# Moving normalisations and one turn-back inside a fused early-fusion attention loop

## The chip, the cores and the metric

The kernel runs on one NeuronCore of a Trainium2 chip. The metric is the device time of one launch in microseconds. The core has five engines that run their own instruction streams and meet only at semaphores: PE (TensorE, matrix products and transposes into the eight PSUM banks), DVE (VectorE), ACT (ScalarE), POOL (GpSimd) and SP (SyncE, which here issues the transfers). Every wait in this kernel is written by hand.

## The reference

Thirty-two items are computed. Each is a sequence of 159 tokens of width 192: 82 image tokens (patch embedding and layer norm) and 77 text tokens (five GPT layers). Behind the concatenation stands the joint stage, which the change touches:

```python
h = h + attn(layernorm(h))      # 12 heads in 4 groups, relative positions
h = h + ffn(layernorm(h))       # 192 -> 768, GELU, 768 -> 192

# attn(query), per item:
q, k, v = grouped_proj(query, Wq) * SCALE, grouped_proj(query, Wk, bk), grouped_proj(query, Wv, bv)
content_score = einsum('bind,bjnd->bnij', q + r_w_bias * SCALE, k)
pos_score = rel_shift_gather(einsum('bind,tnd->bnit', q + r_r_bias * SCALE, r_head), s, shift=1)
attn_prob = softmax(content_score + pos_score, axis=-1)
attn_out = (attn_prob @ v).reshape(b, s, D_MODEL) @ Wo + bo
return layer_norm(query + attn_out, gamma, beta)
```

All arithmetic is fp32.

## The kernel before

The first part (text layers, embeddings) ends near 1310 us. It is left as it is. The joint stage is one loop, written out once per engine, `for u in steps`, with u from -5 to 31. Iteration u works on several items at once: PE computes the content scores of item u (`content`, lines 1290 to 1314), keys and values of item u+1, the positional scores of item u+2 (`position_pair`, three pairs of banks, line 1354), and for item u-1 the transposes of the probabilities (`transposes`, lines 1391 to 1403) and the weighted values (`weighted`). DVE adds the positional scores to the content scores and takes the minimum per row (`add_positions`, L1802, 15 calls per item: three for the left-over rows, then three for each bank 0 to 3). ACT exponentiates (L864) and sums. DVE inverts the sums (`denominators`, L1864), and POOL multiplies the probabilities by them (`normalise`, L712, three times, then `normalise_left`, L718 and L720).

Four items form a group of 636 rows, cut into five tiles of 128 rows (the last has 124). Work per tile is placed by tables, keyed by u mod 4; an entry (lag, j) means tile j of group u // 4 + lag:

- `FRONT_AT`: the tile's first layer norm is turned for the projections (`turn`, L1430, bank 4, after DVE's L1936).
- `WO_AT`: the output projection (`project_tile`, L1466). In the next iteration DVE adds the residual (L1818) and takes the statistics and multiplies (`attention_norm`: L1809, L1812, L1826), while POOL forms the inverse root and finishes the norm (its own `attention_norm`: L692, L694, L703, L706).
- `BACK_AT`: the second layer norm. DVE takes statistics (`hidden_statistics`), POOL the root (`inverse_root`), DVE scales (`hidden_norm`, L1874, into `x4`), PE turns the tile back (`turn_back`, L1437 and L1438), ACT copies it into `x4T` (`turned_back`, L881). The first tile of an iteration uses bank 5, a second one bank 4.
- `HIDDEN_AT` and `DOWN_J_AT`: the feed-forward part. Even iterations (u mod 4 = 0 or 2) have three up-projections (`up`, L1447 and L1450) with GELU on ACT (L891), odd ones have the down-projections (`down_tile`, L1458).

In an even iteration ACT loads the GELU table in the middle and does the item's last six exponentials at the very end; in an odd iteration all exponentials are done in the middle. `free4` and `free5` are the lists of waits that PE takes before it writes bank 4 or 5; `backs` counts the turn-backs issued so far, of both banks, and `xn_ok` counts ACT's copies of them.

Of the kernel before, what the change touches and what calls it, by code (L numbers as in the profile page):

```python
# [91 lines left out]
FRONT_AT = {0: ((1, 0), (1, 1)), 1: ((1, 2),), 2: ((1, 3),), 3: ((1, 4),)}  # L92
BACK_AT = {0: ((-1, 1),), 1: ((-1, 2),), 2: ((-1, 3), (-1, 4)), 3: ((0, 0),)}
WO_AT = {0: ((-1, 2),), 1: ((-1, 3), (-1, 4)), 2: ((0, 0),), 3: ((0, 1),)}
# [19 lines left out]
def early_fusion(nc, patches, ids, pos_ids, mask, tok_emb, pos_emb, w_a, w_b, w_c, w_c2, rows, w_rel, w_prep,  # L114
                 w_tok, w_v, w_o, w_fc, w_out, r_joint, consts, out_rows, h_in, pos_scratch):
    ctx = ExitStack()
    with ctx:
# [449 lines left out]
        def _(pool):  # L567
# [154 lines left out]

            for u in steps:
                for k in jobs(WO_AT, u - 1):
                    attention_norm(k)
                if is_item(u - 1):
                    normalise(u - 1, 0)
                for k in jobs(BACK_AT, u):
                    inverse_root(rs4, mv4, rows_of(k), k, EPS, mv4_ok, ve4_ok, rs4_ok, x4_ok)
                if is_item(u - 1):  # L730
                    normalise(u - 1, 1)
                    normalise(u - 1, 2)
                    normalise_left(u - 1)
                for k in jobs(FRONT_AT, u + 1):
                    m = rows_of(k)
                    inverse_root(rsx, mvx, m, k, EPS, mvx_ok, vex_ok, rsx_ok, xq_ok)
                for k in jobs(FRONT_AT, u + 1):
                    m = rows_of(k)
                    need(pool, xq_ok, k, 1)
                    nc.gpsimd.tensor_tensor(hc[0:m, k % RH, :], hc[0:m, k % RH, :], jrow[0:m, 3, :], ALU.add).then_inc(hb_j.sem, 1)  # L740

            def hidden_root(k):
                inverse_root(rs4, mv4, rows_of(k), k, EPS, mv4_ok, ve4_ok, rs4_ok, x4_ok)

            for hh in range(3):
                normalise(B - 1, hh)
            normalise_left(B - 1)
            attention_norm(LK + 1)
# [240 lines left out]
        def _(pe):  # L989
# [266 lines left out]
            pe.wait_ge(pads.sem, 8)  # L1256
            fronts, backs, wos, downs, hiddens = 0, 0, 0, 0, 0

            lefts = 0
# [9 lines left out]
            def free4(u):  # L1269
# [3 lines left out]
                need(pe, xt_ok, fronts, 0)  # L1273
                need(pe, xn_ok, backs, 0)
                free_left()

            def free5(u):

                need(pe, vv_ok, done(u), 2)
                need(pe, xn_ok, backs, 0)  # L1280
                free_left()
# [8 lines left out]
            def content(n):  # L1290
# [3 lines left out]
                need(pe, xt_ok, fronts, 0)  # L1294
                need(pe, xn_ok, backs, 0)
                need(pe, tk_ok, n, 2)
# [172 lines left out]
            for u in steps:  # L1469
# [51 lines left out]
                for k in back[0:1]:  # L1521
                    free5(u)
                    need(pe, vv_ok, done(u + 1), 2)
                    turn_back(k, bank[5])
                    backs += 1
                for k in front[1:2]:
                    free4(u)
                    turn(k)
                    fronts += 1
                for k in back[1:2]:  # L1530
                    free4(u)
                    turn_back(k, bank[4])
                    backs += 1
                if hidden:
                    need(pe, gj_ok, hiddens, 0)
# [82 lines left out]
        def _(dve):  # L1618
# [258 lines left out]
            for u in steps:  # L1877
# [3 lines left out]
                if is_item(u):  # L1881
# [6 lines left out]
                    for g in range(2):  # L1888
                        need(dve, sm_ps, u, g + 1)
                        add_positions(u, bank[g], g, sm_sb)  # L1890
                if is_item(u - 1):
                    denominators(u - 1)
                for k in jobs(WO_AT, u - 1):
                    attention_norm(k)
                if is_item(u):
                    for g in range(2, 4):
                        need(dve, sm_ps, u, g + 1)
                        add_positions(u, bank[g], g, sm_sb)
                if is_item(u + 1):
                    n = u + 1  # L1900
# [30 lines left out]
                for k in jobs(FRONT_AT, u + 1):  # L1931
# [5 lines left out]
                                    mvx[0:m, k % 3, 0:1], rsx[0:m, k % 3:k % 3 + 1], ALU.subtract, ALU.mult).then_inc(xq_ok.sem, 1)  # L1937

            def project_norm(k, b):
                residual(k, b)  # L1940
                attention_norm(k)

            denominators(B - 1)
            project_norm(LK + 1, bank[7])
# [143 lines left out]
```

## Time and profile before

| | us |
|---|---|
| median of the runs (1997.05 to 1999.19) | 1997.85 |
| the profiled execution, its own time | 1998.28 |
| its span, first to last instruction | 1996.5 |
| PE busy in the span | 1860.9 (93%) |
| DVE, ACT, POOL busy | 1513.6, 1340.0, 1301.7 |
| joint loop, first content score to the end | 1333.1 to 1996.5 |

A page of the profile gives shares over the whole span, in which the text stage weighs most. For a change in the joint loop its timeline and its windows say more: which engine is busy throughout an iteration, and where it stands idle. A number in square brackets in a timeline row is the idle time just before the row, with what ended it. Matmul rows overlap, since they are pipelined; their start times are what to compare.

### The profile page before, as it was taken

How to read it: one execution, taken by the hardware profiler on the slowest of the kernel's cores; microseconds unless marked ns; L12 is line 12 of the kernel's file. 1: busy time of each engine (PE TensorE's matmuls, PEld its weight loads, DVE VectorE, ACT ScalarE, POOL GpSimd, SP SyncE). 2: the span in 40 equal slices, each digit the busy share in tenths (PEclk: the TensorE clock that was granted, in tenths of full speed). 3: DMA queues.
4: the chain of work that ended last, by engine and by line, in shares of the span. 5: the costliest groups of instructions: out<-in, count | busy, mean ns of one | idle time of the engine just before them, and what ended most of it. 6: DMA issues, size and time to landing. Idle time of an engine off the chain costs nothing.

```text
span 1996.5 us, 65819 instructions
## 1 busy us (share of the span) xinstructions
PE 1860.9 (93%) x24910; PEld 1389.1 (70%) x24910; DVE 1513.6 (76%) x3818; ACT 1340.0 (67%) x3002; POOL 1301.7 (65%) x1746
## 2 busy tenths in 40 slices
PE   5899999999999999999999998868899999999988
PEld 3677777777777777777777776635566666665666
DVE  3789898888898988998888987546666666666552
ACT  1386877777777777777777775036676667767752
POOL 4787778777777777877777877424545454545343
PEclk7799999999999999999999999879999999999999
DMA  6000000100001000100000001357655655565520
GB/s 225 10 12 2 2 3 2 54 2 2 2 3 54 2 2 3 54 2 2 3 2 4 12 10 42 98 149 193 159 150 141 165 142 146 137 168 128 151 57 19
DMA packets 99892, 125.63 MB, mean 63 GB/s; under 512 B 7373, under 2 KB 87515, under 8 KB 95185
## 3 DMA queue, kind: packets, MB, share of 16 engines
q1 hardware_dynamic: 98382, 118.96, 21.8%
q8 instruction: 204, 3.34, 0.7%
q0 software_dynamic: 1200, 2.46, 0.4%
q14 instruction: 106, 0.87, 0.1%
HBM read 66.88 MB, written 54.51 MB: 61 GB/s over the span
## 4 chain that ended last, share of the span: by engine, by line
PE 58%; DVE 22%; issue 12%; POOL 4%; ACT 2%; DMA 2%; SPq 0%; DVEq 0%; POOLq 0%; ACTq 0%
PE bank L1103 8%; PE bank L1180 5%; PE bank L1458 4%; DVE rden L1718 4%; PE bank L1015 4%; PE bank L1183 4%; DVE rden L1717 4%; PE bank L1062 3%; PE bank L1447 2%; PE bank L1391 2%; DVE ej L1802 2%; PE bank L1466 2%; PE bank L1354 2%; PE bank L1025 2%; PE bank L1312 2%
## 5 line engine op out<-in xcount | busy, mean ns | idle before, releaser
L600 POOL TENSOR_TENSOR sc<-sc,ext 77x924 f32<-77x924 f32 x160 | 316.8, 1980 | 40.1 <-DVE sc L1652 38.5
L821 ACT ACTIVATE pT<-bank 77x462 f32<-77x462 f32 x320 | 159.0, 546 | 167.6 <-PE bank L1025 167.1
L864 ACT ACTIVATE ej<-ej,mn 128x159 f32<-128x159 f32 x480 | 198.2, 418 | 47.5 <-DVE mn L1802 47.3
L1652 DVE TENSOR_TENSOR sc<-bank,cst 77x924 f32<-77x924 f32 x160 | 178.0, 1113 | 62.0 <-PE bank L1015 61.7
L1103 PE MATMUL bank<-wc,gel 128*128 128x192 f32 (+1 forms) x1200 | 215.8, 330 | 5.4 <-DVE k_last L1709 3.4
L1103 PEld LDWEIGHTS bank<-wc,gel 128*128 128x128 f32 (+1 forms) x1200 | 196.1, 187 | 14.8 <-issue 10.5
L605 POOL TENSOR_TENSOR sc<-sc,mx 77x924 f32<-77x924 f32 x80 | 138.6, 1732 | 82.9 <-DVE mx L1657 82.9
L1657 DVE TENSOR_REDUCE mx<-sc 77x12 f32<-77x924 f32 x160 | 175.9, 1099 | 0.3 <-POOL sc L600 0.2
L1025 PE MATMUL bank<-cst,sc 77*77 77x77 f32 x1920 | 162.9, 236 | 8.9 <-DVE sc L1652 8.9
L1025 PEld LDWEIGHTS bank<-cst,sc 77*77 77x77 f32 x1920 | 158.3, 151 | 17.7 <-issue 10.9
L815 ACT ACTIVATE sc<-sc 77x924 f32<-77x924 f32 x160 | 156.0, 975 | 1.3
L692 POOL TENSOR_SCALAR rs<-mv 128x1 f32<-128x1 f32 x80 | 24.5, 306 | 201.6 <-DVE mv L1812 200.8
L849 ACT ACT_TABLE_LOAD x115 | 147.5, 1283 | 2.1
L815 ACT ACT_TABLE_LOAD x114 | 146.3, 1283 | 2.0
L1180 PE MATMUL bank<-nT,wc 128*128 128x308 f32 x480 | 145.3, 425 | 0.7 <-issue 0.7
L1802 DVE CUSTOM_DVE_ANT_0 ej<-bank,pos_in 128x159 f32<-128x159 f32 x480 | 124.1, 318 | 26.6 <-PE bank L1300 25.5
L806 ACT ACTIVATE gel<-bank,wc 128x308 f32<-128x308 f32 x240 | 108.5, 500 | 32.2 <-PE bank L1183 30.0
L640 POOL TENSOR_TENSOR nb<-x,row 128x192 f32<-128x192 f32 (+1 forms) x100 | 72.4, 724 | 88.0 <-DVE r L1686 82.6
L712 POOL TENSOR_TENSOR ej<-ej,rd 128x512 f32<-128x512 f32 x96 | 99.0, 1046 | 12.9 <-DVE rd L1864 12.9
L1718 DVE RECIPROCAL rden<-bank 64x77 f32<-64x77 f32 x160 | 101.8, 637 | 5.0
L1062 PE MATMUL bank<-wa,hT 128*77 128x192 f32 x320 | 86.4, 352 | 20.0 <-DVE aT L1721 19.7
L1717 DVE RECIPROCAL rden<-bank 128x77 f32<-128x77 f32 x160 | 100.9, 630 | 2.5 <-PE bank L1054 2.4
(192 smaller groups left out, 5182.1 us busy)
## 6 DMA issues: line engine op xcount, KB each, us to landing
pos_scratch<-pos_out SPq DMA_DIRECT2D x128, 285.0 KB, 4.4
pos_in<-pos_scratch SPq DMA_DIRECT2D x32, 954.0 KB, 5.5
pos_scratch<-pos_left SPq DMA_DIRECT2D x64, 142.5 KB, 3.3
pos_in<-pos_scratch SPq DMA_DIRECT2D x32, 238.5 KB, 6.3
row<-in_rows SPq DMA_DIRECT2D x5, 672.0 KB, 5.2
pat<-in_patches SPq DMA_DIRECT2D x21, 153.0 KB
hc<-h_in SPq DMA_DIRECT2D x32, 96.0 KB
out<-yj SPq DMA_DIRECT2D x32, 96.0 KB
```

Source lines behind the costliest of these rows:

```text
L600: nc.gpsimd.tensor_tensor(sc[:, k, :, :], sc[:, k, :, :], e.broadcast_to([TXT, NH, TXT]), ALU.add).then_inc(biased.sem, 1)
L815: nc.scalar.activation(sc[:, k, :, :], sc[:, k, :, :], ACT.Exp).then_inc(expd.sem, 1)
L821: nc.scalar.activation(pT[:, 6 * half:6 * half + 6, :].rearrange("p h k -> p (h k)"), bank[half][0:TXT, 0:6 * TXT], ACT.Identity).then_inc ...
L864: nc.scalar.activation(e, e, ACT.Exp, bias=mn[:, p, k:k + 1], scale=-1.0, accum_out=dn[:, p, k:k + 1]).then_inc(ex_ok.sem, 1)
L1025: last = nc.tensor.transpose(bank[half][0:TXT, i * TXT:(i + 1) * TXT], sc[:, n % RING, 6 * half + i, :], ident[0:TXT, 0:TXT])
L1103: last = mm(bank[7][0:m, 0:D], gel[:, c, cols], wc2[:, l % 2, c * D:(c + 1) * D], start=(c == 0), stop=(c == MH - 1))
L1180: mm(bank[5 + k][:, 0:HT], wc[:, l % 2, m * 128:(m + 1) * 128], nT[:, k, cols], start=True, stop=False)
L1652: V.tensor_tensor(dst, src, msk, ALU.mult).then_inc(masked.sem, 1)
L1657: V.tensor_reduce(mx[:, k, :], sc[:, k, :, :], AX.X, ALU.max).then_inc(maxed.sem, 1)
L1717: V.reciprocal(rden[:, 0:TXT], pe_out[:, 2 * TXT:3 * TXT]).then_inc(rden_ok.sem, 1)
L1718: V.reciprocal(rden[64:128, TXT:2 * TXT], pe_out[0:64, TXT:2 * TXT]).then_inc(rden_ok.sem, 1)
L1802: V.tensor_tensor_reduce(ej[:, p, slot, 0:S], src[:, hh * S:(hh + 1) * S], pos_in[:, p, row_, :], 1.0, FMAX, ALU.add, ALU.min, mn[:, p, sl ...
```

## The change

Three edits, all in the joint loop, and no instruction more or less:

1. Odd items are inverted and normalised in their own iteration: `denominators(u)` at the end of DVE's iteration u, the four multiplications at the end of POOL's. Even items stay where they were, in the iteration behind their own.
2. Where an iteration has two attention norms (u mod 4 = 2), DVE does the second one behind the sums of banks 2 and 3, not ahead of them.
3. The last tile of a group is turned back in iterations with u mod 4 = 3, not 2. It comes first there (bank 5), and the next group's first tile, until now alone and in bank 5, comes second (bank 4). PE's waits for bank 4 and bank 5 now count only the turn-backs that went through that bank (`back4`, `back5`).

```diff
-BACK_AT = {0: ((-1, 1),), 1: ((-1, 2),), 2: ((-1, 3), (-1, 4)), 3: ((0, 0),)}
+BACK_AT = {0: ((-1, 1),), 1: ((-1, 2),), 2: ((-1, 3),), 3: ((-1, 4), (0, 0))}
@@ POOL
             for u in steps:
+                early = u % 2 == 0
                 for k in jobs(WO_AT, u - 1):
                     attention_norm(k)
-                if is_item(u - 1):
+                if is_item(u - 1) and not early:
                     normalise(u - 1, 0)
                 for k in jobs(BACK_AT, u):
                     inverse_root(rs4, mv4, rows_of(k), k, EPS, mv4_ok, ve4_ok, rs4_ok, x4_ok)
-                if is_item(u - 1):
+                if is_item(u - 1) and not early:
                     normalise(u - 1, 1)
                     normalise(u - 1, 2)
                     normalise_left(u - 1)
...
+                if is_item(u) and u % 2:
+                    for hh in range(3):
+                        normalise(u, hh)
+                    normalise_left(u)
...
-            for hh in range(3):
-                normalise(B - 1, hh)
-            normalise_left(B - 1)
@@ PE: free4(u) and content(n)
-                need(pe, xn_ok, backs, 0)
+                need(pe, xn_ok, back4, 0)
@@ PE: free5(u)
-                need(pe, xn_ok, backs, 0)
+                need(pe, xn_ok, back5, 0)
@@ PE: for k in back[0:1]
                     turn_back(k, bank[5])
                     backs += 1
+                    back5 = backs
@@ PE: for k in back[1:2]
                     turn_back(k, bank[4])
                     backs += 1
+                    back4 = backs
@@ DVE
-                if is_item(u - 1):
+                if is_item(u - 1) and u % 2:
                     denominators(u - 1)
-                for k in jobs(WO_AT, u - 1):
+                for k in jobs(WO_AT, u - 1)[0:1]:
                     attention_norm(k)
                 if is_item(u):
                     for g in range(2, 4):
                         need(dve, sm_ps, u, g + 1)
                         add_positions(u, bank[g], g, sm_sb)
+                for k in jobs(WO_AT, u - 1)[1:]:
+                    attention_norm(k)
...
+                if is_item(u) and u % 2:
+                    denominators(u)
...
-            denominators(B - 1)
```

The changed kernel has its lines 3 further down on PE, 5 to 7 on DVE and none to 1 on POOL.

DVE in u = 14 (u mod 4 = 2), from the sums of bank 1 on (`ej,mn<-bank,pos_in` is one sum, `rd` the reciprocal, `st3`, `mv3`, `u3` an attention norm). Before:

```order
L1802 ISA ej,mn<-bank,pos_in 128x159
L1802 ISA mn 128x1
L1864 RECIPROCAL rd<-dn 128x15
L1809 BN_STATS st3<-r3 128x6
L1812 BN_AGGR mv3<-st3 128x2
L1826 SCALAR_TENSOR_TENSOR u3<-r3,mv3,jrow 128x192
L1809 BN_STATS st3<-r3 124x6
L1812 BN_AGGR mv3<-st3 124x2
L1826 SCALAR_TENSOR_TENSOR u3<-r3,mv3,jrow 124x192
L1802 ISA ej,mn<-bank,pos_in 128x159
```

The same place in the changed kernel:

```order
L1807 ISA mn 128x1
L1814 BN_STATS st3<-r3 128x6
L1817 BN_AGGR mv3<-st3 128x2
L1831 SCALAR_TENSOR_TENSOR u3<-r3,mv3,jrow 128x192
L1807 ISA ej,mn<-bank,pos_in 128x159
L1807 ISA mn 128x1
...
L1814 BN_STATS st3<-r3 124x6
L1817 BN_AGGR mv3<-st3 124x2
L1831 SCALAR_TENSOR_TENSOR u3<-r3,mv3,jrow 124x192
L1910 COPY vj<-bank 128x12x16
```

The reciprocal is gone from there, and the second norm stands behind the last six sums.

POOL from the end of u = 15 (its last sums are `hc<-hc,jrow`) into u = 16. Before:

```order
L740 TENSOR_TENSOR hc<-hc,jrow 128x192 x2
L692 TENSOR_SCALAR rs3<-mv3 128x1
L694 TENSOR_TENSOR rs3<-rs3,cst 128x1
L703 TENSOR_TENSOR h2<-u3,rs3 128x192
L706 TENSOR_TENSOR h2<-h2,hc 128x192
L712 TENSOR_TENSOR ej<-ej,rd 128x4x128
L692 TENSOR_SCALAR rs4<-mv4 128x1
L694 TENSOR_TENSOR rs4<-rs4,cst 128x1
L712 TENSOR_TENSOR ej<-ej,rd 128x4x128 x2
L718 TENSOR_TENSOR ej<-ej,rd 128x480
L720 TENSOR_TENSOR pk<-ej,rd 128x384
```

The same place in the changed kernel:

```order
L741 TENSOR_TENSOR hc<-hc,jrow 128x192 x2
L712 TENSOR_TENSOR ej<-ej,rd 128x4x128 x3
L718 TENSOR_TENSOR ej<-ej,rd 128x480
L720 TENSOR_TENSOR pk<-ej,rd 128x384
L692 TENSOR_SCALAR rs3<-mv3 128x1
L694 TENSOR_TENSOR rs3<-rs3,cst 128x1
L703 TENSOR_TENSOR h2<-u3,rs3 128x192
L706 TENSOR_TENSOR h2<-h2,hc 128x192
L692 TENSOR_SCALAR rs4<-mv4 128x1
L694 TENSOR_TENSOR rs4<-rs4,cst 128x1
```

The five multiplications of item 15 now stand in one block ahead of the norm and the root of u = 16.

PE in u = 15 (u mod 4 = 3), around its turn-backs (`cst,x4`). Before:

```order
L1458 MATMUL bank<-wout,gj 128x192 x6
L1437 MATMUL bank<-cst,x4 128x128
L1438 MATMUL bank<-cst,x4 128x128
L1391 MATMUL bank<-cst,ej 128x128 x12
L1398 MATMUL bank<-cst,ej 128x128 x3
```

The same place in the changed kernel:

```order
L1461 MATMUL bank<-wout,gj 128x192 x6
L1440 MATMUL bank<-cst,x4 128x124
L1441 MATMUL bank<-cst,x4 128x124
L1440 MATMUL bank<-cst,x4 128x128
L1441 MATMUL bank<-cst,x4 128x128
L1394 MATMUL bank<-cst,ej 128x128 x12
L1401 MATMUL bank<-cst,ej 128x128 x3
```

The turn-back of the 124-row tile has come here from u = 14.

## Rows read from the trace of the kernel before

**Rows 1.** windows, u = 12 to 15: us; busy PE, PEld, DVE, ACT, POOL; clock
```profile
1550.02:1569.80 19.78, 18.87 (x208) 11.17 (x207) 11.17 (x50) 12.95 (x38) 8.99 (x14) 1.00 0.63 162
1569.80:1588.83 19.03, 18.97 (x243) 13.64 (x242) 12.99 (x55) 14.66 (x55) 9.03 (x14) 1.00 0.50 128
1588.83:1610.27 21.44, 18.97 (x207) 11.18 (x207) 12.79 (x56) 13.37 (x38) 11.63 (x20) 1.00 0.57 152
1610.27:1630.29 20.02, 19.95 (x250) 14.62 (x249) 13.83 (x58) 14.66 (x55) 10.38 (x17) 1.00 0.56 148
```

**Rows 2.** timeline, PE, u = 14: start, us, operation, [gap, releaser]
```profile
1588.83 1.00 PE L1300 MATMUL bank<-tk,xT 64*32 64x477 f32 x8
...
1595.93 0.87 PE L1354 MATMUL bank<-rx,xT 64*32 64x380 f32 x16 [0.98 <-DVE mn L1802]
...
1600.08 0.30 PE L1437 MATMUL bank<-cst,x 128*128 128x128 f32 x1 [0.35 <-DVE x L1874]
...
1601.63 0.30 PE L1437 MATMUL bank<-cst,x 124*128 124x124 f32 x1 [1.14 <-DVE x L1874]
...
1601.87 1.24 PE L1447 MATMUL bank<-x4T,wfc 128*128 128x318 f32 x4
```

**Rows 3.** timeline, PE, u = 15 and 16
```profile
1623.48 0.27 PE L1437 MATMUL bank<-cst,x 128*128 128x128 f32 x1
...
1641.42 0.30 PE L1430 MATMUL bank<-cst,xq 128*128 128x128 f32 x1 [0.88 <-issue]
```

**Rows 4.** timeline, DVE, u = 14
```profile
1592.34 0.24 DVE L1864 RECIPROCAL rd<-dn 128x15 f32<-128x15 f32 x1
...
1593.39 0.36 DVE L1809 BATCH_NORM_STATS2 st<-r 124x6 f32<-124x192 f32 x1
...
1594.33 0.32 DVE L1802 CUSTOM_DVE_ANT_0 ej<-bank,pos_in 128x159 f32<-128x159 f32 x1
...
1599.55 0.38 DVE L1874 TENSOR_SCALAR x<-h,mv,rs 128x192 f32<-128x192 f32 x1 [0.35 <-POOL rs L694]
1600.39 1.09 DVE L1874 TENSOR_SCALAR x<-h,mv,rs 124x192 f32<-124x192 f32 x1 [0.46 <-POOL rs L694]
```

**Rows 5.** timeline, POOL, u = 14
```profile
1597.63 1.04 POOL L712 TENSOR_TENSOR ej<-ej,rd 128x512 f32<-128x512 f32 x1
1598.64 0.22 POOL L692 TENSOR_SCALAR rs<-mv 128x1 f32<-128x1 f32 x1
```

**Rows 6.** timeline, ACT, u = 16
```profile
1639.55 0.91 ACT L891 ACTIVATE gj<-bank,wout 128x318 f32<-128x318 f32 x2
...
1640.74 0.37 ACT L881 ACTIVATE x4T<-bank 128x256 f32<-128x256 f32 x1
```

**Rows 7.** timeline, POOL: around the start of u = 16; the last block
```profile
1628.54 1.21 POOL L740 TENSOR_TENSOR hc<-hc,jrow 128x192 f32<-128x192 f32 x2 [4.23 <-DVE xq L1936]
1634.56 0.45 POOL L692 TENSOR_SCALAR rs<-mv 128x1 f32<-128x1 f32 x1 [4.81 <-DVE mv L1812]
...
1947.28 3.05 POOL L712 TENSOR_TENSOR ej<-ej,rd 128x512 f32<-128x512 f32 x3 [4.26 <-DVE rd L1864]
...
1951.23 0.96 POOL L720 TENSOR_TENSOR pk<-ej,rd 128x384 f32<-128x384 f32 x1
```

**Rows 8.** one line's instructions: L1826, min/median/max ns
```profile
L1826 DVE SCALAR_TENSOR_TENSOR u<-r,mv,jrow x40: 417/419/1222, 1381.6 to 1964.3; 128x192 f32<-128x192 f32 x32, 124x192 f32<-124x192 f32 x8
```

**Rows 9.** timeline, PE, u = 4
```profile
1403.95 0.30 PE L1437 MATMUL bank<-cst,x 128*128 128x128 f32 x1 [1.06 <-DVE x L1874]
...
1405.46 0.45 PE L1430 MATMUL bank<-cst,xq 128*128 128x128 f32 x1 [1.10 <-issue]
```

**Rows 10.** timeline, PE, u = 30 and 31
```profile
1918.97 0.30 PE L1437 MATMUL bank<-cst,x 128*128 128x128 f32 x1 [3.52 <-DVE x L1874]
...
1920.95 2.33 PE L1447 MATMUL bank<-x4T,wfc 128*128 128x318 f32 x4
...
1940.54 0.30 PE L1437 MATMUL bank<-cst,x 128*128 128x128 f32 x1 [2.87 <-DVE x L1874]
```

More of the change, by code:

```diff
@@ L1257, in _ @@
             fronts, backs, wos, downs, hiddens = 0, 0, 0, 0, 0
+            back4, back5 = 0, 0
             lefts = 0
@@ L1294, in content @@
                 need(pe, xt_ok, fronts, 0)
-                need(pe, xn_ok, backs, 0)
+                need(pe, xn_ok, back4, 0)
                 need(pe, tk_ok, n, 2)
```

## The prediction

> **What bounds the kernel now.** I read the table of windows first, one window per iteration of the joint loop [rows 1], then the timeline of TensorE (PE) [rows 2, 3], and then the engines that PE waits for [rows 4 to 6]. I call an iteration by u mod 4: kind 0, 1, 2 or 3. In the settled part (u = 8 to 27) four iterations (kinds 0 to 3) take 19.78 + 19.03 + 21.44 + 20.02 = 80.27 us, and PE is busy for 18.87, 18.97, 18.97 and 19.95 us of them [rows 1], at a granted clock of 1.00, which is the 2.4 GHz level. No other engine is above 15 us. So PE sets the pace, and only its gaps can be won: 2.5 us in kind 2, 0.9 us in kind 0, nothing in kinds 1 and 3.
>
> Kind 2 has three gaps [rows 2]: 0.98 us until the last positional sums of VectorE (DVE) have left the banks, 0.35 us for the first turn-back's input, and 1.14 us for the second's. Kind 0 has one of 0.88 us ahead of the second front turn [rows 3]; the profile says "issue", but the instruction also waits in its code for ScalarE's (ACT's) copy of the bank-5 turn-back, which ends at 1641.11 [rows 6], 0.3 us ahead of it. Below, times inside an iteration count from its first score matmul (u = 14: 1588.83; u = 16: 1630.29).
>
> **Kind 2, the sums.** DVE does the reciprocal and both attention norms before the last six sums: 1592.34 to 1594.33, 1.99 us, of which one norm is 0.94 [rows 4]. The change takes the reciprocal away (item u-1 is odd) and puts the second norm behind the sums; only the first norm stays ahead of them, 0.9, so they end 1.1 us earlier. PE then resumes at 7.10 - 1.10 = 6.00, while its own work before it ends near 6.12: the 0.98 us goes entirely, with 0.1 us to spare.
>
> **Kind 2, the first turn-back.** GpSimd (POOL) does both attention norms before the root that this turn-back needs. The second norm's end is almost unmoved: before, its statistics waited some 1.5 us for POOL to finish the first norm, and it ended at 8.80, where the first normalise starts [rows 5]; now they arrive about 1.3 us later (behind the six sums), with POOL just free, and as the first norm is 0.15 earlier without the reciprocal, I take 8.65. That normalise of 1.01 us by starts is no longer there, since odd items are done. The root starts at 8.65, not 9.81, and the scaling that follows it ends at 9.95, not 11.10 [rows 4, 5]. PE's work ahead of it ends near 9.9 once the 0.98 is gone, so it turns back at 10.1, not 11.25.
>
> **Kind 2, the second turn-back** moves to kind 3, with its statistics, root and scaling. From the first turn-back's start to the next up-projection PE took 1.79 us (1600.08 to 1601.87 [rows 2]); now 0.27. That would start the projection at 10.35, but it also needs ACT's first GELU pair. In kind 0, where ACT has the same queue up to there (exponentials, table load, copies), the pair ends at 10.17 [rows 6], and 0.3 us to PE, as behind ACT's copy in kind 0, gives 10.45. Before: 13.04. **Gain 2.6 us**; six such iterations (u = 6, 10, ..., 26): -15.6. Behind it PE transposes the probabilities; their normalisation is long done.
>
> **Kind 3, what is added.** PE: two small transposes, +0.25 us, six times (u = 7, ..., 27): +1.4. Their cover: the added tile's norm is an iteration old; its root waits on POOL for this iteration's norm and one normalise (1.0), so x of the added tile is there at about 8.9 and that of the new group's first tile at 10.5 (held by a POOL normalise as the second one of kind 2 was, 1.09 against 0.38 [rows 4]). PE asks for them at 13.2 [rows 3], so 2.7 us of cover; the left-row copies of banks 4 and 5, which it also needs, end over a microsecond earlier by my reading of the code and the timeline (an estimate). If that cover were gone it would cost what kind 2 has now, 1.1 to 1.5 us. ACT's bank-4 copy (0.4) then follows its bank-5 copy and is done before the last transposes ask for bank 4, some 2 us on.
>
> **Kind 0, the bank waits.** `back4` counts only the turn-backs through bank 4, so the front turn no longer waits for the bank-5 copy. PE comes to it at 10.1, not 11.13 [rows 3]; the up-projection behind it is held to 10.45 by the same GELU pair. I take the gap itself: u = 8, 12, 16, 20, 24, **-4.6 us** (0.88 to 0.97 each). Bounds: 0.5 if the GELU pair comes later, 0.97.
>
> **The early normalisation.** An odd item's reciprocal follows DVE's last scaling and falls into its idle time before the next residual. POOL adds 4.9 us behind its last sum (1947.28 to 1952.19 for such a block [rows 7]). In kind 3 that sum ends at 1629.75 [rows 7], so the block ends at 4.3 of kind 0. The next norm on POOL started at 1634.56, which is 4.27 [rows 7]: it is not delayed by more than 0.1, and it has 1.0 us less to do before the root. From kind 1, with one such sum at the end, not two, it ends about 0.6 sooner. Cost: 0, with +0.1 per kind 0 as the bad end.
>
> What could suffer is DVE under a busy POOL. The rows show that it happens: the scaling takes 0.38 or 1.09 us [rows 4] and the multiplication of the attention norm 417 to 1222 ns [rows 8], nearly all of the same shape. The fast scaling of the first tile ran while POOL worked on one column, the slow one beside a normalise [rows 4, 5]. In kind 0 the norm multiplication (at 4.06) will meet the block's end (4.3) and lose 0.2 us, which the missing reciprocal (0.15 of the 1.99 us, after two norms) pays back. The Trainium skill, "SBUF — State Buffer", section Who interferes with whom, states that a VectorE instruction with two SBUF inputs, or in a two-port mode, waits for the whole of a GpSimd instruction that reads SBUF, and that one with at most one SBUF input does not contend. By that rule the nine sums, which read one operand from PSUM, keep their pitch, and nothing is added to my sum.
>
> **First groups and the end.** u = 4: gaps of 1.06 and 1.10 us [rows 9]. The turn-back's input comes over 1 us earlier and the bank wait is gone, both together 2.2; some of it may go to ACT's position copy, which the transposes need too, some may come back because the clock does not drop behind the gaps: -2.2 (1 to 3). u = 30: no downs and no position work cover the chain; gap 3.52, then 1.14, then four matmuls in 2.33 us instead of 1.24 at the lower clock [rows 10, 2]. Root and x come 1.2 us earlier, the second turn-back (1.55) is gone: -2.9. u = 31 gets that turn-back; its gap of 2.87 [rows 10] splits in two and ends at 10.9 instead of 10.1, while POOL's normalise releases the later transposes at the same time: +0.6 (0 to 1). u = 28: -0.2 (no reciprocal ahead of the sums). After the loop both kernels have the same order. Together -4.7.
>
> **The sum.** -15.6 + 1.4 - 4.6 - 4.7 = -23.5 us. The profiled run took 1998.28 us (span 1996.5), so 1974.8; it lies 0.4 above the median of the runs shown, so I give 1974.4.
>
> **Rivals.** (A) *ACT's GELU pair takes the place of the gaps.* If the pair stays some 0.8 us later in kind 2 than in kind 0 (an estimate: it now follows the 0.98 us gap), PE wins 1.8 instead of 2.6 there, 0.5 instead of 0.9 in kind 0, and half of the -4.7: -10.8 + 1.4 - 2.5 - 2.4 = -14.3, or 1983.6. For: the GELU pair and PE meet within 0.1 us. Against: ACT's queue in kind 2 has the same work as in kind 0, where the pair ends at 10.17, and what delays it in kind 2 now is the late second position pair of PE, behind the 0.98 us gap.
>
> (B) *Slower: POOL's block holds DVE's sums.* The block now covers the first three to four microseconds of each even iteration, where DVE does nine sums. If a sum is held as the scaling is (1.09 for 0.38 [rows 4]), sums and POOL instructions alternate: about four of the nine pass until the block ends near 5.5, the other five follow by 6.7 instead of 3.5 in kind 0, and 2.2 us are lost in kind 2. About 2.7 us in each of 14 even iterations is +38, less 23.5: 2012. It decides from about 1.7 us of delay per even iteration. Against it: sums beside POOL's small norm operations hold their step of 0.24 (six from 1594.33, PE released at 1595.93 [rows 2, 4]); for it: none of these sums ever ran beside a normalise.
>
> (C) *Nothing changes* because the waits only move to kind 3 and to the banks: 1994 to 2002. Against: kind 3 has 2.7 us of cover.
>
> (D) *More is won*, by a higher clock in groups 0 and 1 and at the end: 1966 to 1969.
>
> **How the numbers follow.** Forecast (1970 to 1979) 0.72; A 0.17; B 0.03; C 0.05; D 0.03. Faster by over 0.2% (4 us, about what a measurement of this kernel can tell from no change) 0.92, within 0.2% 0.05, slower 0.03. The bounds of the unknown terms are 0.5 for kind 0, 1 for u = 4, u = 30 and u = 31, and the whole of A, so the range goes from 1968 to 1986.
>
> **What would show it.** Right: kind 2 takes 18.9 us, kind 3 20.3, kind 0 18.9, kind 1 19.0, together 77.1 us; no gap before PE's second position pair; POOL's three normalises in one block before an even iteration's first norm; the scaling in kinds 0 and 2 near 0.38 us. Wrong: sums in even iterations with a step over 0.24 (B); a gap ahead of the second up-projection with GELU as its releaser (A); a gap before the turn-backs of kind 3 (C).

## The result, and the profile after

The changed kernel takes **1975.82 us** (median of 4 runs, 1973.28 to 1976.39); the kernel before, on the same chip, 1998.52 us (1997.05 to 1999.41). The ratio is 0.9886, with an interval of 0.9871 to 0.9901, so it is 1.1% faster. The forecast was 1974.4 us with a range of 1968 to 1986. The profiled run of the changed kernel took 1973.28 us (span 1971.5), 25.0 us less than that of the kernel before. Its lines are numbered up to nine higher: L1303 is the first score matmul, L1357 the position pair, L1440 the turn-back, L1450 the up-projection, L1807 the sums, L1831 the multiplication of the attention norm, L1879 the scaling.

The table of windows, iterations u = 12 to 15, answers to [rows 1]. Columns: window, length, then busy time of PE, PEld, DVE, ACT, POOL with the number of instructions, the granted clock of TensorE, the DMA share, GB/s.

```profile
1540.27:1558.99 18.72, 18.72 (x207) 11.22 (x207) 10.34 (x49) 12.80 (x38) 8.34 (x14) 1.00 0.60 154
1558.99:1578.03 19.04, 18.97 (x244) 13.64 (x243) 13.15 (x56) 14.65 (x55) 10.16 (x16) 1.00 0.55 143
1578.03:1597.00 18.97, 18.42 (x206) 10.97 (x205) 11.03 (x52) 12.67 (x37) 9.90 (x17) 1.00 0.63 166
1597.00:1617.23 20.23, 20.16 (x252) 14.82 (x251) 14.58 (x62) 14.91 (x56) 11.63 (x20) 1.00 0.59 155
```

Read the first number behind each window against the second. Together the four take 76.96 us, where they took 80.27 and 77.1 was forecast. PE is busy for all but 0.07 us, at most, of each of kinds 0, 1 and 3; only kind 2 has a gap left, 0.55 us. PE's timeline shows where (u = 14, then u = 15, 16 and 30; times in us, start and busy, with the idle time before an instruction and its releaser in brackets at the end):

```profile
1583.33 1.62 PE L1357 MATMUL bank<-rx,xT 64*32 64x380 f32 x28
1584.88 1.34 PE L1450 MATMUL bank<-x4T,wfc 128*128 128x318 f32 x4
...
1588.35 0.30 PE L1440 MATMUL bank<-cst,x 128*128 128x128 f32 x1 [0.55 <-DVE x L1879]
1588.49 0.27 PE L1441 MATMUL bank<-cst,x 128*128 128x128 f32 x1
1588.60 1.24 PE L1450 MATMUL bank<-x4T,wfc 128*128 128x318 f32 x4
...
1610.20 0.27 PE L1440 MATMUL bank<-cst,x 124*128 124x124 f32 x1
...
1610.42 0.27 PE L1440 MATMUL bank<-cst,x 128*128 128x128 f32 x1
...
1627.45 1.34 PE L1450 MATMUL bank<-x4T,wfc 128*128 128x318 f32 x4
...
1894.95 0.40 PE L1440 MATMUL bank<-cst,x 128*128 128x128 f32 x1 [2.58 <-DVE x L1879]
1895.36 2.33 PE L1450 MATMUL bank<-x4T,wfc 128*128 128x318 f32 x4
```

The 28 position matmuls of u = 14 run in one piece, so the wait for the sums (0.98 in [rows 2]) is gone. The turn-back comes at 10.32 after the iteration's start, behind a gap of 0.55 instead of 0.35, and the wait of 1.14 for the second tile has left the iteration. In kind 3 both tiles are turned back at 13.2 without a gap. In u = 16 the gap of 0.88 [rows 3] is gone, and the up-projection starts at 10.22. In u = 30 the gap went from 3.52 to 2.58, and the matmuls behind it still take 2.33 us [rows 10].

The other side of the 0.55 us stands in POOL's and DVE's timelines:

```profile
1577.85 2.04 POOL L712 TENSOR_TENSOR ej<-ej,rd 128x512 f32<-128x512 f32 x2
1579.84 0.99 POOL L718 TENSOR_TENSOR ej<-ej,rd 128x480 f32<-128x480 f32 x1
1580.79 0.83 POOL L720 TENSOR_TENSOR pk<-ej,rd 128x384 f32<-128x384 f32 x1
...
1584.63 0.42 POOL L692 TENSOR_SCALAR rs<-mv 124x1 f32<-124x1 f32 x1
...
1586.91 0.22 POOL L692 TENSOR_SCALAR rs<-mv 128x1 f32<-128x1 f32 x1
1587.22 0.57 POOL L694 TENSOR_TENSOR rs<-rs,cst 128x1 f32<-128x1 f32 x1
```

```profile
1579.48 0.32 DVE L1807 CUSTOM_DVE_ANT_0 ej<-bank,pos_in 128x159 f32<-128x159 f32 x1
...
1579.73 0.32 DVE L1807 CUSTOM_DVE_ANT_0 ej<-bank,pos_in 128x159 f32<-128x159 f32 x1
...
1587.82 0.38 DVE L1879 TENSOR_SCALAR x<-h,mv,rs 128x192 f32<-128x192 f32 x1 [1.08 <-POOL rs L694]
```

POOL's block ends at 1581.62; the sums run beside it with a step of 0.25, as before. The second norm occupies POOL from 1584.63 to 1586.91, and only then does the root for the second layer norm (the hidden root, `rs<-mv` at 1586.91) start: 8.88 after the iteration's start, 9.81 before.

Blocks of the joint stage, from the starts of its iterations:

| | before | after | difference | forecast |
|---|---|---|---|---|
| kind 2, u = 6 to 26 (6) | 21.44 each | 18.96 each | -14.9 | -15.6 |
| kind 3, u = 7 to 27 (6) | 20.01 (u = 11) | 20.23 | +1.2 | +1.4 |
| kind 0, u = 8 to 24 (5) | 19.78 (u = 12) | 18.72 | -5.2 | -4.6 |
| u = 4 | 18.03 | 15.48 | -2.55 | -2.2 |
| u = 28, 30, 31 (31 up to the next up-projection) | 60.57 | 58.55 | -2.0 | -2.5 |
| whole joint stage to the end | 663.37 | 639.84 | -23.5 | -23.5 |

The remaining 1.5 us of the 25.0 lie ahead of the joint stage, in code that both kernels share. That part took between 1331 and 1338 us in the traces of this study, the same kernel included (1331.7 and 1333.4 for the changed one). So totals are told with their intervals below, and beside them stands the **loop time**, from the start of u = 0 to the start of u = 31, which two traces of the changed kernel give as 573.58 and 573.95 us.

### The profile page after: what moved, and what is told of

Same layout as the page of the kernel before. It is cut to its first block, busy times and chain, and to the rows that moved or that the text cites. A ratio compares the mean times of both kernels' runs of the same rounds, so it can differ in the third digit from the quotient of the medians.

```text
span 1971.5 us, 65815 instructions
## 1 busy us (share of the span) xinstructions
PE 1856.6 (94%) x24910; PEld 1388.3 (70%) x24910; DVE 1501.3 (76%) x3818; ACT 1335.5 (68%) x3002; POOL 1300.4 (66%) x1746
## 4 chain that ended last, share of the span: by engine, by line
PE 58%; DVE 22%; issue 12%; POOL 3%; ACT 2%; DMA 2%; SPq 0%; DVEq 0%; POOLq 0%; ACTq 0%
PE bank L1105 8%; PE bank L1182 5%; PE bank L1461 4%; DVE rden L1723 4%; PE bank L1017 4%; PE bank L1185 4%; DVE rden L1722 4%; PE bank L1064 3%; PE bank L1450 2%; DVE ej L1807 2%; PE bank L1469 2%; PE bank L1394 2%; PE bank L1027 2%; PE bank L1357 2%; DVE mx L1662 2%
## 5 line engine op out<-in xcount | busy, mean ns | idle before, releaser
L1807 DVE CUSTOM_DVE_ANT_0 ej<-bank,pos_in 128x159 f32<-128x159 f32 x480 | 124.0, 318 | 26.4 <-PE bank L1303 25.3
L692 POOL TENSOR_SCALAR rs<-mv 128x1 f32<-128x1 f32 (+1 forms) x80 | 25.3, 316 | 136.6 <-DVE mv L1817 135.3
L712 POOL TENSOR_TENSOR ej<-ej,rd 128x512 f32<-128x512 f32 x96 | 98.1, 1042 | 17.8 <-DVE rd L1869 17.8
```

The costliest lines, as they stand in the source:

```text
L1807: V.tensor_tensor_reduce(ej[:, p, slot, 0:S], src[:, hh * S:(hh + 1) * S], pos_in[:, p, row_, :], 1.0, FMAX, ALU.add, ALU.min, mn[:, p, sl ...
```

## The experiments

| run | total, median us | ratio to before (interval) | loop us |
|---|---|---|---|
| before | 1998.1 to 1999.1 | | 597.63 |
| changed kernel | 1975.82; again 1975.61 | 0.9886; 0.9887 (0.9871 to 0.9903) | 573.58; 573.95 |
| early normalisation alone | 1993.3 | 0.9976 (0.9967 to 0.9986) | 591.68 |
| second norm behind the sums alone | 2008.77 | 1.0055 (1.0038 to 1.0072) | 603.80 |
| moved turn-back and counts alone | 1987.66 | 0.9951 (0.9934 to 0.9967) | 585.97 |
| separate counts alone | 1990.4 | 0.9963 (0.9949 to 0.9977) | 590.28 |
| all but the separate counts | 1988.59 | 0.9947 (0.9930 to 0.9963) | 586.97 |
| all but the early normalisation | 1997.93 | 0.9988 (0.9974 to 1.0002) | 594.54 |
| all but the norm behind the sums | 1977.2 | 0.9896 (0.9880 to 0.9913) | 576.06 |
| hidden root first | 1969.34 | 0.9855 (0.9838 to 0.9871) | 569.51 |
| and GELU pair first | 1970.35 | 0.9855 (0.9840 to 0.9871) | 567.25 |
| and root first in odd iterations | 1967.14 | 0.9848 (0.9834 to 0.9863) | 567.11 |
| late root in kind 3 | 1994.4 | 0.9981 (0.9972 to 0.9991) | 593.59 |

### Each part alone, from the kernel before

The first three runs take one part of the diff each, the fourth takes the separate counts without the move. **Early normalisation alone:**

> The kernel before with the first part of the change alone: an odd item's denominators and normalisation stand in its own iteration. Theory (GpSimd's place in line held the first turn-back, DVE's place in line held the sums): with the reciprocal (0.25) gone from DVE's queue the gap before the last position pair in u=14 shrinks from 0.98 to about 0.8, GpSimd's hidden root starts 1.0 earlier (8.8 instead of 9.81 after the iteration's start), the two gaps at the turn-backs (0.35 and 1.14) become 0 and about 0.5; iterations u=6, 10, 14, ... 20.2 to 20.4 instead of 21.44, others unchanged, and the whole about 1990.5 (1988 to 1993). Rival B (the sums run beside GpSimd's block and get slower): sums at a pitch over 0.30, these iterations 21.9 or more, the whole over 2000. Rival (parts only work together): 1998.

Its PE timeline (u = 14) shows a gap of 0.86 before the position pair and one of 0.87 ahead of the second turn-back; the last line is from ACT's timeline:

```profile
1595.16 0.87 PE L1356 MATMUL bank<-rx,xT 64*32 64x380 f32 x16 [0.86 <-DVE mn L1804]
...
1600.18 0.30 PE L1439 MATMUL bank<-cst,x 124*128 124x124 f32 x1 [0.87 <-issue]
```

```profile
1599.49 0.38 ACT L883 ACTIVATE x4T<-bank 128x256 f32<-128x256 f32 x1
```

The root starts at 8.68 (1596.86 less 1588.18), as expected; but kind 2 comes to 20.65, not 20.2 to 20.4, and the loop gains 5.95, not 7.5. The mechanism is right for the sums and the first turn-back. The second one waits for something that the trace doesn't name, since both tiles' scalings end at 1598.99. By the code it also waits for ScalarE's copy of the first one, through the count that the third part splits, and that copy ends at 1599.87, 0.31 before it starts; the run without the separate counts, below, shows the same wait in kind 3.

**Second norm behind the sums alone:**

```
-                for k in jobs(WO_AT, u - 1):
+                for k in jobs(WO_AT, u - 1)[0:1]:
                     attention_norm(k)
 ...
+                for k in jobs(WO_AT, u - 1)[1:]:
+                    attention_norm(k)
```

> The kernel before with the second part alone: the second tile norm stands behind the last sums on DVE. Theory: the gap of 0.98 before the last position pair goes, and TensorE meets it again at the turn-back, since GpSimd's chain to the hidden root is not shortened and begins its second norm about 0.3 later: gap at the first turn-back 1.3 to 1.7 instead of 0.35, iterations of kind 2 21.4 to 21.75, the whole 1998 to 2001 (no gain). Rival (each part brings its own gap's worth): kind 2 20.5, the whole 1992.5.

Both expectations fell: the total is 10.7 us **longer**. 6.2 us of it lie in the loop, and 4.5 us in the part ahead of the joint stage of its profiled run (1337.6 against 1333.1), which this edit does not touch. In the loop two things happen. The timelines of DVE and of PE in u = 14:

```profile
1600.90 0.36 DVE L1809 BATCH_NORM_STATS2 st<-h 124x6 f32<-124x192 f32 x1 [1.15 <-POOL h L706]
```

```profile
1601.98 0.93 PE L1354 MATMUL bank<-rx,xT 64*32 64x190 f32 x32 [1.11 <-DVE pos_out L1833]
1603.27 0.30 PE L1437 MATMUL bank<-cst,x 128*128 128x128 f32 x1 [0.35 <-DVE x L1874]
...
1604.81 0.44 PE L1437 MATMUL bank<-cst,x 124*128 124x124 f32 x1 [1.14 <-DVE x L1874]
...
1605.25 2.33 PE L1447 MATMUL bank<-x4T,wfc 128*128 128x318 f32 x4
```

First, while the last tile is still turned back in kind 2, its statistics wait on DVE for the second norm on POOL (1.15), and DVE's position copies are queued behind them; PE waits 1.11 for these instead of 0.98 for the sums. Second, the three gaps now lie within 3.9 us, and a lower clock follows, which the windows of u = 10 and u = 14 show:

```profile
1511.40:1533.01 21.61, 18.98 (x207) 11.17 (x206) 12.79 (x56) 13.17 (x38) 11.81 (x20) 1.00 0.58 153
1591.84:1616.50 24.66, 22.03 (x207) 13.14 (x207) 12.89 (x56) 13.29 (x38) 11.81 (x20) 0.86 0.62 167
```

The iterations have the same instructions, and the lower clock costs 3.05 us. u = 14 and 22 are longer in this way, u = 6 by 1.6 us; u = 10, 18 and 26 (21.61 to 21.63) are not: they are where the first expectation had them. In the kernel before, with nearly the same gaps spread over 6.7 us, no kind 2 iteration has it.

**The moved turn-back with the counts, and the counts alone:**

```
-BACK_AT = {0: ((-1, 1),), 1: ((-1, 2),), 2: ((-1, 3), (-1, 4)), 3: ((0, 0),)}
+BACK_AT = {0: ((-1, 1),), 1: ((-1, 2),), 2: ((-1, 3),), 3: ((-1, 4), (0, 0))}
```

> The kernel before with the third part alone: the last tile of a group is turned back one iteration later, with the separate counts for banks 4 and 5. Theory: in kind 2 the wait of 1.14 and the turn-back itself (0.23) go, 0.98 and 0.35 stay (kind 2 20.1, six times -1.35), kind 3 is 0.25 longer (20.25) and waits for nothing there, kind 0 loses its 0.88 (18.9), u=4 loses 2.2 to 2.5, u=30 about 1: the whole about 1984.5 (1982 to 1987). Rival (the wait goes with the tile): kind 3 over 20.8, the whole 1989 or more.

> The kernel before with separate counts for banks 4 and 5 alone, nothing moved: bank 4 no longer waits for the copy out of bank 5. Theory: kind 0 loses its gap of 0.88 before the turn (18.9 instead of 19.78; five of them) and u=4 its waits of about 2.2; kinds 1, 2, 3 unchanged: the whole about 1991.8 (1990.5 to 1993). Rival (the gap is handed to the next wait, the GELU pair that the up-projection asks for): kind 0 still 19.5 or more, the whole over 1996.

The counts alone do what was expected: kind 0 takes 18.73 and u = 4 15.48, kinds 1 to 3 are unchanged, and the loop is 7.35 shorter. Only u = 30 is 0.55 longer (23.59), which was not expected. With the move the total (1987.66) lies just above the range of its expectation, and two steps missed: u = 30 became 0.2 longer instead of 1 shorter (its gap is 4.22 instead of 3.52), and kind 2 comes to 20.6, not 20.1, because the wait at the first turn-back grew from 0.35 to 1.11. The timelines of PE and DVE in its u = 14 show the latter:

```profile
1588.33 0.87 PE L1355 MATMUL bank<-rx,xT 64*32 64x380 f32 x16 [0.98 <-DVE mn L1805]
1593.17 0.30 PE L1438 MATMUL bank<-cst,x 128*128 128x128 f32 x1 [1.11 <-DVE x L1877]
```

```profile
1591.94 1.09 DVE L1877 TENSOR_SCALAR x<-h,mv,rs 128x192 f32<-128x192 f32 x1 [1.89 <-POOL rs L694]
```

Before, POOL did two roots in a row, and the first tile's scaling ran beside the second root, in 0.38. With the second root gone, POOL goes straight from the first into its normalise, and the scaling takes 1.09.

### One part taken out of the changed kernel

**All but the separate counts:**

> The changed kernel with one count for all turned-back tiles again, so that bank 4 also waits for the copy out of bank 5. Theory: kind 0 gets back its gap before the turn (18.72 becomes 19.6 to 19.8, five times), u=4 gets back 2.5, and in kind 3 the second turn-back waits for ScalarE's copy of the first (0.5 to 0.9 each, 20.23 becomes 20.7 to 21.1, six times): about 1986 (1984 to 1989). Rival (the separate counts matter in kind 0 alone): kind 3 stays at 20.23, 1982.5.

Confirmed: kind 0 is 19.76 again, u = 4 18.09, and kind 3 is 21.15, which is 0.92 more in each of five iterations and in u = 7 (5.5 us). The second turn-back of its u = 15 starts 0.31 behind ScalarE's copy of the first (PE's timeline, then ACT's):

```profile
1624.04 0.30 PE L1439 MATMUL bank<-cst,x 128*128 128x128 f32 x1 [0.72 <-issue]
```

```profile
1623.35 0.38 ACT L883 ACTIVATE x4T<-bank 128x248 f32<-128x248 f32 x1 [1.10 <-PE bank L1440]
```

So the moved tile brings a new use for the separate counts. Without them the loop is 13.4 us longer, though they brought 7.35 alone.

**All but the early normalisation:**

> The changed kernel with the odd item's normalisation back in the next iteration. Theory (GpSimd's block sits between the second norm and the hidden root, and the root's x runs beside the rest of the block and then takes 1.09 instead of 0.38): hidden root 10.0 after the start of a kind 2 iteration, x ready at 12.0, gap at its turn-back about 2.2 instead of 0.55, kind 2 20.6 (18.96 now), kind 3 unchanged, u=30 about 1.9 longer: about 1987.5 (1985 to 1990). Rival (what the run of the second part alone showed in u=6, 14 and 22: a long gap is followed by a lower granted clock): kind 2 23 or more in some iterations, 1993 or more.

The gap is as expected, 2.26. But the rival was right as well, if not in its size (22.4, not 23 or more): a lower clock follows. PE in its u = 14:

```profile
1599.75 0.30 PE L1438 MATMUL bank<-cst,x 128*128 128x128 f32 x1 [2.26 <-DVE x L1877]
...
1602.51 2.54 PE L1392 MATMUL bank<-cst,ej 128*128 128x128 f32 x12
```

The twelve transposes take 2.54 us, where they took 1.53 before. The windows of u = 26 and of u = 14, with the same instructions and gaps of 2.25 and 2.26,

```profile
1828.67:1849.46 20.79, 18.50 (x206) 10.97 (x205) 11.86 (x53) 12.68 (x37) 11.05 (x18) 1.00 0.56 149
1587.61:1610.02 22.41, 20.12 (x206) 12.17 (x205) 11.96 (x53) 12.79 (x37) 11.05 (x18) 0.92 0.57 151
```

differ by 1.62 us and by the clock alone; five of the six kind 2 iterations are like the second (22.20 to 22.42). So the loop is 21.0 us longer than in the changed kernel, more than three times what this part gained alone, and nearly the whole change is lost without it. The runs of this kernel lie 10 us apart (1991.02 to 2001.13), so the 21.0 of the one traced run is no exact price.

**All but the norm behind the sums:**

> The changed kernel with the second tile norm ahead of the last sums again. Theory (with the early normalisation, GpSimd gets both norms early and its hidden root starts at 8.7): one gap of 0.86 before the last position pair in kind 2 and none at the turn-back, instead of none and 0.55: kind 2 19.3 instead of 18.96, u=30 0.2 shorter: after plus 1.8, about 1977.5. Rival (the second part is worth its whole 0.98): kind 2 19.8 or more, 1981.

Kind 2 is 19.41, with one gap of 0.87 before the position pair and none at the turn-back. So this part is worth 0.45 per iteration, not 0.98: what it takes from the sums it largely gives back at the root. The loop is 2.5 us longer.

### Does POOL's order hold the last 0.55, and what is late next

POOL does the second norm ahead of the hidden root, and DVE its statistics. The next run turns both round:

```
 DVE:   for k in jobs(BACK_AT, u):
            hidden_statistics(k)
+       for k in jobs(WO_AT, u - 1)[1:]:
+           attention_norm(k)
 POOL:  for k in jobs(BACK_AT, u):
            inverse_root(rs4, ...)
+       for k in jobs(WO_AT, u - 1)[1:]:
+           attention_norm(k)
```

> The changed kernel with the hidden statistics (DVE) and the hidden root (GpSimd) of kind 2 ahead of the second tile norm. Theory (the 0.55 left at the turn-back is the second norm's 2.3 on GpSimd, which now starts 0.6 later than before): hidden root at 7.2 to 7.4 instead of 8.88, no gap at the turn-back, kind 2 18.42 instead of 18.96, six times; in u=30 the gap of 2.58 falls to about 1.0 and the up-projection behind it gets its full clock back (2.33 becomes 1.34): after less 5.5, about 1970 (1968 to 1973). Rival (DVE now waits in line for the tile's residual from GpSimd ahead of its position copies): TensorE waits at the last position pair by up to 0.5, no gain, 1975.

The total (1969.34) is where it was expected, the split is not quite. Kind 2 is 18.73 and not 18.42. In its u = 14 PE turns back at once, and then stands before the up-projection until the first GELU pair ends (PE's timeline, then ACT's):

```profile
1587.04 0.27 PE L1443 MATMUL bank<-cst,x 128*128 128x128 f32 x1
1587.40 1.34 PE L1452 MATMUL bank<-x4T,wfc 128*128 128x318 f32 x4
...
1891.54 0.30 PE L1442 MATMUL bank<-cst,x 128*128 128x128 f32 x1 [0.92 <-DVE x L1881]
1892.11 1.34 PE L1452 MATMUL bank<-x4T,wfc 128*128 128x318 f32 x4 [0.16 <-ACT gj L895]
```

```profile
1586.43 0.91 ACT L895 ACTIVATE gj<-bank,wout 128x318 f32<-128x318 f32 x2
```

The pair ends at 1587.34, PE starts 0.06 later. In u = 30 the gap is 0.92 instead of 2.58, the clock stays at 1.00 (0.92 in the changed kernel), and the iteration takes 17.72 instead of 20.60: 1.66 from the gap, the rest from the clock and the work it slowed.

The next run therefore puts the GELU pair ahead of ACT's second position copy, and the one after it also puts the roots ahead of the first normalise in odd iterations:

```
                     copy_positions(u + 2, 1)
-                    copy_positions(u + 2, 3)
+                    if not hidden: copy_positions(u + 2, 3)
 ...
                     gelus(hidden[0], 3 * hidden[1])
+                    if is_item(u + 2): copy_positions(u + 2, 3)
```

> The kernel with the root first, and on ScalarE the first GELU pair ahead of the second position copy in iterations of kind 0 and 2. Theory (with x early, the next thing late is the GELU pair: it ended at 10.17 in u=14 and TensorE began the up-projection behind it at 10.23, 0.3 after the turn-back was done): pair 0.42 earlier, kind 2 18.45 instead of 18.73, six times; kind 0, where the turns fill the time to 10.2 anyway, at most 0.1 shorter; root-first less 2, about 1967.3. Rival (the copy that now comes later is waited for at the third position pair or by the stored positions): kind 2 18.73 or more, 1969.3 or more.

> The same with GpSimd's hidden roots ahead of the first part of the normalisation in odd iterations too. Theory (only u=31 waits there: 2.16 and 1.14 before its two turn-backs): x 1.05 earlier, u=31 1.0 shorter, the steady iterations as before: the last kernel less 1.0, about 1966.3. Rival (the first part of the normalisation is then late for the transposes): kinds 1 and 3 longer by up to 0.3, no gain.

> The changed kernel once more beside the two that should beat it, on their chip: 1975.8 (1973 to 1978), the root-first kernels 6 to 9 below it.

In the iterations both theories hold. With the pair earlier kind 2 takes 18.46 and kind 0 18.60, and the loop is 2.26 shorter. Its total (1970.35, expected 1967.3) does not show that: the intervals overlap, and the part ahead of the joint stage alone took 6.7 us more in its profiled run (1337.8 against 1331.1). The odd roots shorten the wait at u = 31's first turn-back from 2.15 to 1.24; from the start of u = 31 to the end the kernel gains 0.6 us, less than the 1.0 expected, and its total can't be told from the two before it. This last kernel is the best of the study against the changed kernel: 0.9848 (0.9834 to 0.9863), against 0.9887 (0.9871 to 0.9903) for the changed kernel in the same comparison; the intervals don't touch. Its windows of u = 12 to 15:

```profile
1540.97:1559.57 18.60, 18.60 (x208) 11.20 (x207) 10.35 (x49) 12.96 (x38) 8.34 (x14) 1.00 0.60 154
1559.57:1578.60 19.03, 18.97 (x244) 13.64 (x243) 13.16 (x56) 14.64 (x55) 10.15 (x16) 1.00 0.56 144
1578.60:1597.06 18.46, 18.46 (x205) 10.99 (x204) 11.13 (x52) 12.68 (x37) 9.76 (x17) 1.00 0.64 170
1597.06:1617.29 20.23, 20.16 (x251) 14.82 (x250) 14.61 (x62) 14.92 (x56) 11.65 (x20) 1.00 0.59 155
```

PE has no gap over 0.07 us left in a settled iteration.

### How much cover kind 3 has

> The changed kernel with both hidden roots of kind 3 behind the whole of GpSimd's normalisation block (3.8 later), to measure the cover that the forecast put at 2.7. Theory: x of the first tile at 12.7 and of the second at 13.5 instead of 8.9 and 10.45 (the second takes 0.38, not 1.09, since no block runs beside it), TensorE asks at 13.2, so kind 3 becomes 20.5 to 20.8 instead of 20.23, six times, u=31 about 3 longer: about 1981 (1979 to 1984). Rival (DVE's queue behind the two x, with the position copy and the residual adds, is what is late then): kind 3 over 21.5, 1986 or more. Rival (no cover, each delay counts in full): kind 3 over 23.5, 2000. If x still takes 1.09 without the block beside it, GpSimd is not what stretches it.

The late root starts the first scaling at 12.27 instead of 8.53, 3.74 later, and kind 3 takes 22.31, 2.08 more. So a root may come about 1.7 us later at no cost, less than the forecast's 2.7. Timelines of DVE and PE in its u = 15:

```profile
1619.86 0.38 DVE L1883 TENSOR_SCALAR x<-h,mv,rs 124x192 f32<-124x192 f32 x1 [3.68 <-POOL rs L694]
1620.69 0.38 DVE L1883 TENSOR_SCALAR x<-h,mv,rs 128x192 f32<-128x192 f32 x1 [0.45 <-POOL rs L694]
...
1621.72 0.80 DVE L1848 COPY pos_left<-bank 128x380 f32<-128x380 f32 x2
```

```profile
1622.72 0.30 PE L1444 MATMUL bank<-cst,x 124*128 124x124 f32 x1 [1.77 <-issue]
```

PE does not wait for the scalings, which end at 1621.07; DVE's left-row copies behind them end at 1622.52, 0.2 before it starts. So the theory (20.5 to 20.8) was wrong and the first rival right (over 21.5, 1986 or more), in the place and in the price. The loop is 20.0 us longer than in the changed kernel: 2.1 to 2.2 in each of the six kind 3 iterations (12.6), 3.7 in u = 3, 1.3 in u = 30, and another 1.8 in u = 23, whose mean clock is 0.93 at the same gap of 1.77. The second scaling takes 0.38 here with no normalise beside it, and 1.09 in the changed kernel, where POOL's block runs (1606.36, beside L712 from 1606.31).

## Why the prediction was right, and where it missed

The time (1974.4 against 1975.82), the range and the four iteration kinds (18.9, 20.3, 18.9, 19.0 against 18.72, 20.23, 18.96, 19.04, from kinds 0, 3, 2, 1) were right. Step by step:

- *The sums' gap goes entirely.* Right, with the forecast's 0.1 to spare: PE's position matmuls run in one piece.
- *Kind 2, the first turn-back at 10.1, from a root at 8.65.* Mis-sized: root 8.88, turn-back 10.32. The second norm starts on POOL at 6.60 whether it stands behind the sums or ahead of them, but its first instruction takes 0.42 behind them (1584.63) and 0.22 ahead of them, where its statistics have long been there. These 0.2 us are the miss; the forecast took them as hidden. A gap of 0.55 is left that the forecast did not list, since PE's work ahead of the turn-back also ended 0.1 sooner than its 9.9. The statistics for the root were there at 1585.83, over a microsecond before POOL came to it, and the root-first run removes the gap: the place of the second norm ahead of the root holds it.
- *The up-projection held to 10.45 by the GELU pair.* In kind 2 it starts at 10.57, held by the turn-back; in kind 0 at 10.22. The pair's end (10.17) was right, the 0.3 us from ACT to PE was too much: it is 0.06. The two misses have opposite signs, so the gains are -14.9 for -15.6 in kind 2 and -5.2 for -4.6 in kind 0. That they come within 0.1 us together is luck.
- *Kind 3, +0.25 with 2.7 us of cover.* The +0.2 is right. The cover is 1.7, because the left-row copies behind the scalings on DVE come late first. The forecast had seen these copies, and its estimate that they end over a microsecond ahead of the turn-backs was right (1608.91 against 1610.20 in the changed kernel), but it gave the cover by the scalings.
- *The early normalisation costs 0.* Right: POOL's block ends at 4.2 of u = 16 (1621.43), and the next norm starts at 4.29. The multiplication of the attention norm was to lose 0.2 there and did not: it takes 0.42 at 1621.34. That DVE's sums are not held by the block, the rival that ended slower, was right as well: they keep their step of 0.25. The Trainium skill, "SBUF — State Buffer", section Who interferes with whom, had it so for an instruction with one SBUF input outside the two-port modes, and the trace agrees. In favour of that rival the forecast said that none of these sums ever ran beside a normalise. That was a misreading: ten of the 480 do in the kernel before, in u = 1 and 2, at the same step (POOL's timeline, then DVE's, u = 2), and these rows could have settled the rival:

```profile
1365.77 3.05 POOL L712 TENSOR_TENSOR ej<-ej,rd 128x512 f32<-128x512 f32 x3 [3.91 <-DVE rd L1864]
```

```profile
1366.04 0.32 DVE L1802 CUSTOM_DVE_ANT_0 ej<-bank,pos_in 128x159 f32<-128x159 f32 x1
...
1366.28 0.32 DVE L1802 CUSTOM_DVE_ANT_0 ej<-bank,pos_in 128x159 f32<-128x159 f32 x1
```

- *u = 4, u = 28, u = 30, u = 31.* -2.55 for -2.2, -0.11 for -0.2, -2.44 for -2.9, +0.53 for +0.6. In u = 30 the up-projection starts at 10.72 instead of 13.23, 2.5 us earlier: the forecast's 1.2 and 1.55, less the same 0.2 us of the root.
- *Rival A, the GELU pair.* In kind 2 it was not what bound the changed kernel, but what was next: it appeared as soon as the 0.55 us was taken away, at 0.3 us. In kind 0 it bound a little already: the pair ends 0.06 before the up-projection, and with the pair earlier the iteration is 0.13 shorter. That is far from the rival's loss of 0.4 there.

What the forecast did not see is how the parts depend on each other. The three parts of the diff change the loop by -5.95, +6.17 and -11.66 us alone, -11.4 in sum, and by -24.05 together. Taken out of the whole they cost 21.0 (early normalisation), 2.5 (norm) and, for the counts alone, 13.4; no run takes the move out of the whole. One reason is the chain: the waits stand one behind the other, and where one goes the next grows. The other is the clock. Of the 21.0 us without the early normalisation, 1.83 more in each of six kind 2 iterations makes 11.0, the lower clock in five of them 7.8, and u = 30 makes 1.8.

## What to carry to other kernels

Before moving work behind something, list what is queued behind it on every engine, for the consumer of a moved step may be the next instruction on the same engine: here a norm moved behind six sums delayed statistics, the position copies behind them, and TensorE. Judge a change of several parts as a whole and its parts by taking them out, since a part that costs 0.5% alone can be worth 0.1% in company (by the loop time; the totals can't tell the latter). After a gap is closed, read the start of the next instruction against the ends of all it waits for; the next bound here stood only 0.3 us away and was freed by the order of two ScalarE instructions.

## What the runs showed of the hardware that was not expected

- **Gaps cost more than their length.** One gap of 2.26 us, or three of 1.11, 0.35 and 1.14 within 3.9 us, was followed by a lower granted clock of TensorE. In the first case it was 0.83 over the 10.27 us behind the gap, part of it (1601.3 to 1604.5) at 0.50, the 1.2 GHz level, where twelve transposes take 2.54 instead of 1.53 us. In the second case four up-projection matmuls take 2.33 instead of 1.24 us. It cost 1.4 to 1.6 us in the first case, 1.6 to 3.05 us in the second. It came in five of six and in three of six like iterations, and behind a gap of 1.77 (late root) in one of six, so equal gaps don't always cause it, and in none where 0.98, 0.35 and 1.14 were spread over 6.7 us; what decides between like iterations stays open. The Trainium skill, "TensorE: Matmul & The Clock Gate", section What's actually happening, has a clock gate that grants one of two levels, 1.2 or 2.4 GHz, by how busy TensorE has been. The trace agrees with the two levels: in the stretches read here the clock is at 0.50 or at 1.00.
- **A scaling on DVE takes 0.38 us beside one-column work of POOL and 1.09 us beside a POOL normalise**, at the same shape. The forecast had read this from the kernel before; the runs switched it both ways by what POOL does at that moment (0.38 to 1.09 in the move alone, 1.09 to 0.38 in the late root). The slow one ends 0.1 to 0.2 us behind the normalise that it runs beside. The Trainium skill, "SBUF — State Buffer", section Who interferes with whom, lists this kind of instruction (one SBUF tensor, scaled) among those that can use the port pair shared with GpSimd and then block for a whole instruction; both runs agree with it.
- **From ScalarE's last GELU to TensorE's first matmul 0.06 us passed**, less than the 0.31 behind ScalarE's copy of a turned-back tile, which three runs show alike (the kernel before in kind 0, the early normalisation alone, all but the separate counts). Why the two differ is not shown.
